# A decoder layer in fp32: cross-attention values with the turned probabilities as weights, one product for high and low keys, later last units

### What is the reference?

```python
scores = einsum('bhsr,btr->bhst', q_lat, c_kv) + einsum('bhsd,btd->bhst', q_rope, k_rope)
scores = where(causal, scores / sqrt(DN + DR), finfo.min)
probs = softmax(scores)
...
# cross-attention: 32 heads in 8 groups of 4, head size 32, 64 context rows
scores = einsum('bsgrd,btgd->bgrst', xq, xk) / sqrt(HEAD_DIM) + mask
out = einsum('bgrst,btgd->bsgrd', softmax(scores), xv)
x = layernorm(x + out)
```

### Which lines change?

Scores: the first 128 rows' block of each head took five products of 128 columns (two of them with the same weights and high and low keys, twice). Now the high and low keys are one moving operand of 256 columns that writes two blocks of a bank; VectorE adds the second block and the causal mask, and then that sum to the first. Cross-attention values: instead of three fp32r passes with the values as weights, a copy to SBUF and eight transposes, each of the eight turned blocks of probabilities is the weight of one fp32 product with 66 moving columns, at the head of the step in which the values were made at the end before. The low part of the probabilities, the copy of the values and the split of the context values fall away, and a unit has one stage less. The units of the last batch begin two half steps later. On ScalarE the rounding of the quantized rows is moved ahead of the cross-attention's early part.

```diff
-X_STAGES = ("xT", "xs", "xp", "xv", "xo")
-X_END = UNIT_STEP[-1] + 8
-LAST_STEP = [3 + 2 * u for u in range(UNITS)]
+X_STAGES = ("xT", "xs", "xp", "xv")
+X_END = UNIT_STEP[-1] + 7
+LAST_STEP = [5 + 2 * u for u in range(UNITS)]
...
-                    for i in ORDER:
+                    for i in ORDER[:-1]:
                         bk, c0 = SBANK[i]
...
+                    both = ps[:, 2, :].rearrange("p (a k) -> p a k", a=SB)[:, 0:SB:SB - 1, :]
+                    rows = keys = slice(0, P)
+                    nc.tensor.matmul(both, qlat[0][:, h, rows], kvT_both[:, :, u, keys], start=True, stop=False)
+                    nc.tensor.matmul(both[:, 0, :], qlat[1][:, h, rows], kvT[0][:, u, keys], start=False, stop=False)
+                    nc.tensor.matmul(both, q_rope[:, h, rows], kr_both[:, :, u, keys], start=False, stop=True).then_inc(scores_ready, 1)
...
                 def cross_values(c, u):
-                    pe.wait_ge(vb_lo, c + 1)
+                    pe.wait_ge(vb_set, 3 * c + 3)
+                    pe.wait_ge(vb_ld, 32 * (c + 1))
                     for k in range(2):
                         settled(("xp", c, u, k))
                         dst = claim(("xv", c, u, k))
-                        for q, (pi, vi) in enumerate(PASSES):
-                            last = nc.tensor.matmul(dst[:VCOL, :], vb[vi][:, 2 * (u // SB) + k, :], xpT[k][pi][:],
-                                                    start=(q == 0), stop=(q == 2))
-                        last.then_inc(filled, 1)
-
-                def turn_cross_values(c, u):
-                    for k in range(2):
-                        settled(("xv", c, u, k))
-                        dst = claim(("xo", c, u, k))
                         for r in range(REP):
-                            last = nc.tensor.transpose(dst[:, VCOL * r:VCOL * r + VCOL], avT[:, k, P * r:P * r + P],
-                                                       ident[:VCOL, :VCOL])
+                            last = nc.tensor.matmul(dst[:, VCOL * r:VCOL * r + VCOL], xpT[k][:, r, :], vb[:, 2 * (u // SB) + k, :],
+                                                    start=True, stop=True)
                         last.then_inc(filled, 1)
...
-                    cross("xo", turn_cross_values)
+                    cross("xv", cross_values)
                     if out:
                         outputs(n - 2, (0, 1))
...
                     cross("xT", turn_rows)
-                    cross("xv", cross_values)
...
-                    u = unit_at(c, l, "xv")
-                    if u is not None:
-                        for k in range(2):
-                            name = ("xv", c, u, k)
-                            nc.scalar.copy(avT[:, k, :], full(name)[:VCOL, :]).then_inc(drained[bank_of(name)], 1)
...
                     turned_rows(n)
+                    rounded_rows(n)
                     if b >= 1:
                         cross_early(b - 1, l)
...
                         dve.wait_ge(scores_ready, 3 * m + min(k + 1, 3))
-                        nc.vector.tensor_tensor(diag, diag, cmask[:], ALU.add).then_inc(masked, 1)
+                        by = cmask
+                        if i == 0:
+                            by = low_mask
+                            nc.vector.tensor_tensor(low_mask[:], ps[:, bk, SEQ - P:SEQ], cmask[:], ALU.add).then_inc(joined, 1)
+                            dve.wait_ge(joined, m + 1)
+                        nc.vector.tensor_tensor(diag, diag, by[:], ALU.add).then_inc(masked, 1)
...
-                    u = unit_at(c, l, "xp")
-                    if u is not None:
-                        for k in range(2):
-                            name = ("xp", c, u, k)
-                            dve.wait_ge(xp_hi, 2 * (UNITS * c + u) + k + 1)
-                            lo(xpT[k][1][:], ring_ap(name).rearrange("p (r s) -> p r s", r=REP), xpT[k][0][:], drained[bank_of(name)])
```

More of the change, by code:

```diff
@@ L157, in ring_uses @@
     out += [("pk",) + key for key in turns_in(n)]
-    for stage in ("xo", 0, 1, "turns", "xs", 2, 3, "ti", "xT", "xv", "xp"):
+    for stage in ("xv", 0, 1, "turns", "xs", 2, 3, "ti", "xT", "xp"):
         if stage == "turns":
@@ L226, in decoder_program @@
         cq = [sb(f"cq{i}", [P, 2, KQ, SEQ], F32R) for i in range(2)]
-        kvT = [sb(f"kvT{i}", [P, 2, SEQ], F32R) for i in range(2)]
-        kr = [sb(f"kr{i}", [P, 2, SEQ], F32R) for i in range(2)]
+        kvT_both = sb("kvT", [P, 2, 2, SEQ], F32R)
+        kr_both = sb("kr", [P, 2, 2, SEQ], F32R)
+        kvT, kr = ([both[:, i] for i in range(2)] for both in (kvT_both, kr_both))
+        for name in ("kvT", "kr"):
+            start[name + "0"], start[name + "1"] = start[name], start[name] + 8 * SEQ
         kv = [sb(f"kv{i}", [P, 2, SB, KVL], F32R) for i in range(2)]
@@ L276, in decoder_program @@
         side = place["at"]
[L277 to L280, removed]
+        xpT = [sb(f"xpT{k}", [P, SB, P], F32) for k in range(2)]
+        vb = sb("vb", [P, GROUPS // 2, VCOL], F32)
         av = sb("av", [P, SEQ], F32)
-        vb = [sb(f"vb{i}", [P, GROUPS // 2, VCOL], F32R) for i in range(2)]
-        side_end = place["at"]
+        side_end = place["at"] = max(place["at"], side + 4 * (2 * (QL + KVL) + KQ * P + 2 * (KVL + DM)))
         lg_at = place["at"]
@@ L293, in decoder_program @@
         rstd1, rstd2, shift1, shift2 = (sb(name, [P, 1], F32) for name in ("rstd1", "rstd2", "shift1", "shift2"))
+        low_mask = sb("low_mask", [P, P], F32)
         spare = place["at"]
@@ L350, in decoder_program @@
         filled, drained = sem("filled"), [sem(f"drained{k}") for k in range(RING)]
-        scores_ready, masked, neg_max = sem("scores_ready"), sem("masked"), sem("neg_max")
+        scores_ready, joined, masked, neg_max = sem("scores_ready"), sem("joined"), sem("masked"), sem("neg_max")
         exp_done, inv_done, norm_done = sem("exp_done"), sem("inv_done"), sem("norm_done")
@@ L365, in decoder_program @@
         kc_ld, vb_ld, mk_ld = sem("kc_ld"), sem("vb_ld"), sem("mk_ld")
-        x_const, kb_zero, kb_hi, kb_lo, vb_set, vb_hi, vb_lo = (sem(s) for s in (
-            "x_const", "kb_zero", "kb_hi", "kb_lo", "vb_set", "vb_hi", "vb_lo"))
+        x_const, kb_zero, kb_hi, kb_lo, vb_set = (sem(s) for s in ("x_const", "kb_zero", "kb_hi", "kb_lo", "vb_set"))
         x1_stat, x1_mean, x1_var, x1_root, x1_done = (sem(s) for s in ("x1_stat", "x1_mean", "x1_var", "x1_root", "x1_done"))
         x2_stat, x2_mean, x2_var, x2_root, x2_done = (sem(s) for s in ("x2_stat", "x2_mean", "x2_var", "x2_root", "x2_done"))
-        xT_hi, xp_hi, xmax, xsub, xexp, xinv, xres = (sem(s) for s in (
-            "xT_hi", "xp_hi", "xmax", "xsub", "xexp", "xinv", "xres"))
+        xT_hi, xmax, xsub, xexp, xinv, xres = (sem(s) for s in ("xT_hi", "xmax", "xsub", "xexp", "xinv", "xres"))
         x2_st, x2_last = sem("x2_st"), [sem(f"x2_last{i}") for i in range(SB)]
@@ L513, in step @@
                             for k in range(2):
-                                sp.dma_start(vb_raw[CTX * k:CTX * k + CTX, :, XD * k:XD * k + XD],
+                                sp.dma_start(vb[CTX * k:CTX * k + CTX, :, XD * k:XD * k + XD],
                                              ctx_in[c].rearrange("t (q k d) -> k t q d", k=2, d=XD)[k]).then_inc(vb_ld, 16)
-                        u = unit_at(c, l, 7)
+                        u = unit_at(c, l, 6)
                         if u is not None and u >= SB:
@@ L1058, in cross_early @@
                                              scale=rstd1[:]).then_inc(x1_done, 1)
-                    u = unit_at(c, l, 6)
+                    u = unit_at(c, l, 5)
                     if u is not None and u >= SB:
@@ L1081, in cross_out @@
                         for k in range(2):
-                            nc.scalar.copy(xpT[k][0][:], full(("xp", c, u, k)).rearrange("p (r s) -> p r s", r=REP)).then_inc(xp_hi, 1)
+                            name = ("xp", c, u, k)
+                            nc.scalar.copy(xpT[k][:], full(name).rearrange("p (r s) -> p r s", r=REP)).then_inc(drained[bank_of(name)], 1)
                 def cross_keys_high(c, hf):
@@ L1115, in turned_rows, with rounded_rows @@
                             whole(qgT[:, 4 * k:4 * k + 4, :], ("tg", t, k))
-                def feed_forward(n):
+                def rounded_rows(n):
                     t = tile_at(n, SCALE_G + 1)
@@ L1123, in feed_forward @@
                         rounded(qu[:], ru, f_au, f_qu, t)
+                def feed_forward(n):
                     t = tile_at(n, GATE)
@@ L1180, in step @@
                             cross_keys_high(c, KEY_STEP[c].index(l))
-                        if l == 2:
-                            act.wait_ge(vb_ld, 32 * (c + 1))
-                            nc.scalar.copy(vb[0][:], vb_raw[:]).then_inc(vb_hi, 1)
                     if 0 <= m < N and m % 2 == 0:
@@ L1338, in cross_sums @@
                 def cross_sums(c, l):
-                    u = unit_at(c, l, "xo")
```

(16 more changed lines are left out.)

### What does the profiler show before the change?

The page is one execution under the profiler, slowest core; times in us unless marked ns, Lnnn a source line. Parts: engine busy times, 40 slices in busy tenths (PEclk is TensorE's granted clock), DMA queues, the critical chain, the costliest instruction groups (busy, mean ns, idle before and its releaser), DMA issues.

```text
span 2516.4 us, 37890 instructions
## 1 busy us (share of the span) xinstructions
PE 2459.9 (98%) x13656; PEld 2114.9 (84%) x13656; DVE 1722.9 (68%) x3539; ACT 1539.0 (61%) x3281; POOL 572.9 (23%) x480
## 2 busy tenths in 40 slices
PE   8999999999999999999999999999999999989998
PEld 6888888888888888888888888888888888867886
DVE  4566666656777776556777765556777776778886
ACT  5655556664666665555665665655666666657874
POOL 2211101220121222221121131311112211255552
PEclk9999999999999999999999999999999999999999
DMA  8344444444323235423323245335323243351232
GB/s 312 111 161 147 143 161 152 144 144 141 121 97 97 90 131 181 140 100 122 110 90 99 89 146 195 117 111 176 106 76 105 91 143 115 112 161 68 77 136 107
DMA packets 168984, 322.42 MB, mean 128 GB/s; under 512 B 20320, under 2 KB 78432, under 8 KB 166240
## 3 DMA queue, kind: packets, MB, share of 16 engines
q1 hardware_dynamic: 168800, 320.00, 38.0%
HBM read 250.74 MB, written 69.21 MB: 127 GB/s over the span
## 4 chain that ended last, share of the span: by engine, by line
PE 84%; ACT 7%; DVE 4%; POOL 2%; issue 2%; POOLq 0%; DVEq 0%
PE ps L730 24%; PE ps L603 10%; PE ps L744 9%; PE ps L817 6%; PE ps L587 5%; PE ps L620 5%; PE ps L704 3%; PE ps L674 3%; PE ps L672 3%; PE ps L675 3%; PE ps L673 3%; PE ps L671 3%; PE ps L694 2%; PE ps L764 2%; PE ps L782 1%
## 5 line engine op out<-in xcount | busy, mean ns | idle before, releaser
L730 PE MATMUL ps<-wvo,outT 128*128 128x512 f32 x3072 | 744.9, 396 | 7.2 <-DVE cq L1305 3.3
L730 PEld LDWEIGHTS ps<-wvo,outT 128*128 128x128 f32 x3072 | 566.1, 188 | 136.1 <-issue 13.7
L941 ACT ACTIVATE prob<-ps,nmax 128x512 f32<-128x512 f32 (+3 forms) x512 | 268.1, 526 | 343.3 <-DVE nmax L1250 338.3
L1325 DVE TENSOR_TENSOR y<-ps,y 128x512 f32<-128x512 f32 x512 | 329.2, 680 | 61.5 <-PE ps L730 58.4
L1625 POOL TENSOR_TENSOR r_turn<-r_turn,sin 128x512 f32<-128x512 f32 x64 | 82.8, 1293 | 991.5 <-ACT r_turn L920 991.5
L603 PE MATMUL ps<-cq,wabs 128*128 128x512 f32 x1152 | 298.6, 403 | 0.3 <-DVE cq L1305 0.3
L948 ACT ACTIVATE prob<-prob,rinv 128x512 f32<-128x512 f32 (+3 forms) x512 | 246.2, 552 | 59.7 <-DVE rinv L1502 59.7
L744 PEld LDWEIGHTS ps<-pT,kv 128*128 128x128 f32 x1536 | 245.3, 188 | 35.4 <-DVE y L1325 4.8
L744 PE MATMUL ps<-pT,kv 128*128 128x512 f32 (+3 forms) x1536 | 262.1, 320 | 7.5 <-DVE y L1325 4.1
L1250 DVE TENSOR_REDUCE nmax<-ps 128x1 f32<-128x512 f32 (+3 forms) x512 | 251.6, 491 | 17.5
L603 PEld LDWEIGHTS ps<-cq,wabs 128*128 128x128 f32 x1152 | 208.1, 190 | 39.8 <-issue 0.6
(11 more groups left out here) (172 smaller groups left out, 4532.5 us busy)
## 6 DMA issues: line engine op xcount, KB each, us to landing
wvo<-keep_o SPq DMA_DIRECT2D x192, 512.0 KB, 5.2
wabs<-keep_q SPq DMA_DIRECT2D x288, 192.0 KB, 2.5
keep_o<-wvo SPq DMA_DIRECT2D x64, 512.0 KB, 5.3
wv_raw<-wvp SPq DMA_DIRECT2D x16, 1152.0 KB, 6.9
keep_q<-wabs SPq DMA_DIRECT2D x96, 192.0 KB, 2.8
pw_raw<-wdm SPq DMA_DIRECT2D x30, 512.0 KB, 3.7
wq_raw<-wqp SPq DMA_DIRECT2D x32, 256.0 KB, 2.6
y<-x SPq DMA_DIRECT2D x4, 2048.0 KB, 10.7
```

The costliest lines, as they stand in the source:

```text
L730: last = nc.tensor.matmul(dst, outT[oi][:, p % 2, hh, P * i:P * i + P], wvo[wi][:, hh, SEQ * g:SEQ * g + SEQ], start=(hh == 0 and c == 0), ...
L941: nc.scalar.activation(prob[:, PCOL[i]:PCOL[i] + P * (i + 1)], ps[:, bk, c0:c0 + P * (i + 1)], ACT.Exp, bias=nmax[:, i:i + 1], accum_out=r ...
L1325: nc.vector.tensor_tensor(dst, full(name), dst, ALU.add).then_inc(drained[bank_of(name)], 1)
```

### How fast was the old version?

| what | value |
|---|---|
| time, median of 3 runs | 2517.53 us (2516.84 to 2518.64) |
| the profiled execution's own time | 2518.2 us |
| its span | 2516.4 us |
| PE busy | 2459.9 us, 98% |
| PEld busy | 2114.9 us, 84% |
| DVE busy | 1722.9 us, 68% |
| ACT busy | 1539.0 us, 61% |
| POOL busy | 572.9 us, 23% |
| PE's share of the chain that ended last | 84% |
| granted TensorE clock, mean | 0.995 |

### What did the forecast say?

TensorE, busy 98% of the span, was taken to bound the kernel. From 2517.5 us the prediction took 21 us for scores, 3 for cross values and 4 for the tail: 2489.5, rounded to 2490 us, between 2475 and 2505.

### What happened to the run time?

The edit saved 1.0% of the run time.

The kernel after takes 2492.14 us (median of 4 runs, 2491.58 to 2492.79), the kernel before 2517.45 us in the same session. The ratio is 0.9899 with a 95% interval of 0.9882 to 0.9916: 25.3 us faster, 1.0%. The profiled execution took 2491.58 us with a span of 2489.6 us, 26.8 us under the span before.

The account below looks back on a forecast made before the run.

Parts of the forecast that it names:

- the three terms: Savings summed in the forecast: 21 us for scores, 3 us for cross-attention values, 4 us for the tail.
- Scores, predicted 21 us: First rows' score block on TensorE: 0.51 us becomes about 0.34 us, saving 0.17 us in each of 128 heads.
- a condition that no other engine makes TensorE wait: Whole kernel: what leaves TensorE's stream should leave the time, as long as no other engine makes it wait instead.
- that for the probabilities behind VectorE's longer chain: VectorE: another 128-column addition per head, 0.3 us, expected hidden; otherwise 38 us, about 2528 us; chance of slower 0.03.
- Cross values, predicted 3 us: Cross-attention values on TensorE: 1.90 us a unit becomes about 1.8 us; 32 units gain about 3 us.
- Tail, predicted a gain of 4 us: Last batch's first units: 8.6 us wait for normalised rows goes, part may return at feed-forward's weights; 4 us counted.

### Why was the prediction right, and where it was not?

The prediction said 2490 us, between 2475 and 2505, and faster with a chance of 0.92; the kernel takes 2492.14 us, 25.3 us less than before. **The main cause is that TensorE's stream became shorter**: TensorE is busy 98% of the span, and its busy time fell by 30.7 us, of which 3.9 us came back as idle time. The two terms are 0.155 us less for the first rows' scores in each of 128 heads (0.51 to 0.35 us a block, 20 us), and 0.2 us less for the values of each of 32 cross-attention units (1.90 to 1.70 us, 6 us) with shorter waits around them. The prediction named this cause. That the number came within 2 us or so is in part luck: each of the three terms gave something else than its size in the sum, and the errors nearly cancel.

**Scores, predicted 21 us.** The size in TensorE's stream was right (0.17 us a head is 21.8 us over 128 heads, taken as 21): the phase of the scores is 19.4 us shorter. The reason is not columns, of which there are 640 before and after, but two products fewer whose pace is that of their weight loads. With 64 of 128 key columns in four of the five products the block still took 0.48 us. The page "TensorE: Matmul & The Clock Gate" of the Trainium skill, section "LDWEIGHTS (loading the stationary operand)", puts a load at the number of columns over 1.2 in nanoseconds, 107 ns for 128; the traces agree for the products, at 0.106 to 0.112 us. They don't for the transposes of the kernel before, whose weights have 128 columns too and which follow each other at 0.06 us. A step with neither cross-attention nor projection gained even 0.23 us, since the 24 output products behind the block took 5.45 us in place of 5.52.

**The step that failed is that this saving reaches the time in every head.** The prediction made it a condition that no other engine makes TensorE wait, and then looked at one wait only, that for the probabilities behind VectorE's longer chain. That chain was nearly hidden, as predicted: one more addition alone, with TensorE's products as before, made the kernel 2 us slower. But TensorE meets the other engines earlier, at the ring of PSUM banks. In 14 steps of the first batch that also make the absorbed query weights of a later head, the block saved 0.16 us and the step gained 0.02 us: the third block of output products waits for a bank that VectorE empties after ScalarE's exponentials, its copy of the rotary product's bank and its cast, a chain that begins at the first score block and is not moved by a shorter last one. In one such step the wait grew from 0.15 to 0.34 us. With the scores' part alone the kernel therefore gained only 10.0 us (2506.28 us). With the rotary copy cut from 2.35 to 1.17 us, in both kernels, the same part gave 22.2 us (2500.86 to 2478.70 us), which shows that its gain was lost behind that copy.

**Cross values, predicted 3 us.** The price was mis-sized a little: sixteen instructions of 0.106 us, 1.70 us, where 1.8 us were expected, so 6 us over 32 units and not 3. What was missed is larger: the copy and the low part that fall away were put at nothing, as off TensorE's path, and with the stage they took waits with them. In the 45 steps with cross-attention both parts gain 15.2 us, where the scores' part alone gives 2.3 us and the change without it (the rest) 8.0 us. This is what made up for the scores' loss. In these steps the idle time of the weight loads falls from 14.4 us to 6.7 us with the rest alone; the scores' part raises it by 5.3 us alone, and by 2.4 us on top of the rest. What in the rest takes the waits away is not shown. A unit lost two claims of ring banks, which also shifts the banks of all later products: the scores of 9 of the 24 units among the heads took the bank of the rotary product, now 3 do. ScalarE lost two copies of 0.58 us and VectorE two low parts for each unit. No run tells these apart.

**Tail, predicted a gain of 4 us; none is shown.** The 4 us were a guess at how much of an 8.6 us wait for the first units' normalised rows would not come back elsewhere. That wait is gone, but as much came in its place: 4.5 us for the feed-forward's inner rows and 4.4 us for the turned probabilities. The tail took 295.3 us before and 296.9 us after; with the scores as before and the new tail it took 295.1 us, so 1.6 us are within the spread of single traces. With the last units put back to their old place the kernel took 2496.63 us (2490.58 to 2497.95), which leaves the worth of the move open. The step that failed took the cross values as free of waits in the tail. Among the heads other products lie between a unit's turned probabilities and its values; in the tail nothing does, since the values now open the next half step, and TensorE waits for ScalarE's copy of the turned probabilities 8 times. What the earlier rounding on ScalarE gave was not measured by itself.

### What carries over to other kernels?

A matrix product with few columns costs its weight load, here 0.11 us with 34 to 128 columns, while 256 columns took 0.12 us and 512 took 0.23: join operands that share weights into one wider product, and as long as products are narrow count instructions, not columns. Before a saving on a busy engine is counted in full, look in each kind of step for the next bank or buffer that the engine must wait for, and what chain frees it; if that chain begins before the saved piece, the saving turns into waiting. Two changes that each shorten one side of such a meeting can give more together than apart: here a saving on TensorE gave 10.0 us alone and 22.2 us once ScalarE's copy was shorter.

### What did the hardware show that was not expected?

A copy of the rotary product's bank that takes 1.2 us less in every second step, on an engine that is 61% busy, made the kernel 15.6 us faster (2516.47 to 2500.86 us), while TensorE stood at 98% before and after. A high share of busy time is thus no sign that an engine doesn't wait: TensorE's instructions were the same, yet in the traces its busy time fell by 6.9 us (2459.9 to 2453.0) and its idle time by 10.6 us (56.5 to 45.9). In the 45 cross-attention steps, at full clock, 3.2 of the 8.1 us gained had counted as busy, so busy time held waiting too. The idle time of the weight loads shows it better: it fell from 24.9 to 6.3 us in the steps with cross-attention or a projection. ScalarE's copy of 32 partitions by 512 took 578 ns and that of 64 partitions 574 ns: 64 partitions cost no more than 32, so two instructions in place of four halved the copy. Here the swap of halves was left out; a form that keeps it was not tried.

A wait in the tail costs more than its length. In the kernel after TensorE waits 4.45 us for the feed-forward's inner rows, after which the granted clock is half, the lower of its levels, 1.2 in place of 2.4 GHz. Windows of PE: span, length, PE busy (instructions), granted clock, DMA share, GB/s.

```profile
2226.00:2231.00 5.00, 4.32 (x21) 1.00 0.58 206
2231.00:2236.40 5.40, 0.98 (x8) 0.81 0.01 5
2236.40:2240.00 3.60, 3.57 (x9) 0.50 0.00 0
2240.00:2244.00 4.00, 3.96 (x15) 0.85 0.00 0
```

The timeline of PE there:

```profile
2236.43 0.77 PE L816 MATMUL ps<-w_hi,qgT 128*128 128x512 f32 x1 [4.45 <-DVE sil L1444]
2236.99 0.63 PE L816 MATMUL ps<-w_lo,qgT 128*128 128x512 f32 x1
2237.42 0.63 PE L816 MATMUL ps<-w_hi,qgT 128*128 128x512 f32 x1
2237.85 0.63 PE L816 MATMUL ps<-w_lo,qgT 128*128 128x512 f32 x1
```

The products follow each other at 0.43 us, not at 0.23 us as later, up to 2241.24: 4.8 us for eleven, 2.3 us more than at full clock (11 x 0.23 = 2.5 us). In the kernel before a wait of 7.2 us at the corresponding place was also followed by a clock of 0.50, but there twelve transposes ran in that stretch and not wide products:

```profile
2263.40:2266.00 2.60, 2.57 (x11) 0.50 0.02 6
```

```profile
2263.41 1.11 PE L753 MATMUL ps<-ident,y 128*128 128x128 f32 x4 [7.21 <-ACT y L1057]
2264.54 1.97 PE L799 MATMUL ps<-ident,qu 128*128 128x128 f32 x8
```

At full clock such transposes take 0.60 us for four and 1.03 us for eight, so about 1.5 us were lost at half clock there. In the kernel after this wait is 2.8 us shorter, and the half clock behind it costs about 0.8 us more.
